# Attention with the query's root mean square factor in the exponential's scale and bias

## The diff under test

The queries are no longer multiplied by their factor ahead of the transposition: GpSimd's L944 goes for the queries (the keys keep it). The sums of squares are stored in another order of heads. Once their power is taken, four DMAs a unit, issued by SyncE, copy the 128 x 4 factors to the partitions on which the score rows lie, each 64 partitions x 2 numbers. VectorE multiplies the negated maximum by the factor, with one new instruction of 128 x 4, and the exponential takes the factor as its scale and the product as its bias. The exponential waits for that product. SyncE's loop is written out, and each unit's DMAs stand in it ahead of a block's window copies.

```diff
@@ ScalarE
-    accum_out=ss[:, u.g, h:h + 1])
+    accum_out=ss[:, u.g, h % 2 * 2 + h // 2:h % 2 * 2 + h // 2 + 1])
...
-    s.wait_ge(maxed, u.n + 1)
+    s.wait_ge(scaled, u.n + 1)
     for i in range(4):
         ex = nc.scalar.activation(pr[:, u.g, i, :], score_b[:, i * P:(i + 1) * P], ACT.Exp,
-                                  bias=nmax[:, u.g, i:i + 1], accum_out=den[:, u.g, i:i + 1])
+                                  bias=bias[:, u.g, i:i + 1], scale=scale[:, u.g, i:i + 1], accum_out=den[:, u.g, i:i + 1])
@@ VectorE
     nc.vector.tensor_reduce(nmax[:, u.g, :], score_b[:, :].rearrange("p (i c) -> p i c", c=P), AX.X, ALU.max,
                             negate=True).then_inc(maxed, 1)
+    v.wait_ge(q_scale[u.g], u.j * (B * 64) + u.b * 64 + 64)
+    v.wait_ge(maxed, u.n + 1)
+    nc.vector.tensor_tensor(bias[:, u.g, :], nmax[:, u.g, :], scale[:, u.g, :], ALU.mult).then_inc(scaled, 1)
...
-    v.wait_ge(q_chain, u.n * 2 - 3)
+    v.wait_ge(q_ready, u.n - 1)
@@ SyncE
+    def spread(j, b, g):
+        n = j * UNITS + (b * HKV + g)
+        sp.wait_ge(q_rms, n + 1)
+        if n >= HKV:
+            sp.wait_ge(exped, n - HKV + 1)
+        for w in range(2):
+            for hh in range(2):
+                sp.dma_start(scale[hh * BLK:(hh + 1) * BLK, g, 2 * w:2 * w + 2],
+                             ss[w * BLK:(w + 1) * BLK, g, 2 * hh:2 * hh + 2]).then_inc(q_scale[g], 16)
...
+    for j in range(TPB):
+        for b in range(B):
+            for g in range(HKV):
+                spread(j, b, g)
+                if g == HKV - 1:
+                    window(j, b)
@@ GpSimd
-    normalise(m1[:, u.g], m2[:, u.par], ss[:, u.g], q_chain, u.n, q_ready)
+    nc.gpsimd.tensor_tensor(m1[:, u.g], m1[:, u.g], m2[:, u.par], ALU.add).then_inc(q_ready, 1)
+    nc.gpsimd.tensor_tensor(ss[:, u.g], ss[:, u.g], k.mhalf[:, 0:G], ALU.pow).then_inc(q_rms, 1)
```

More of the change, by code:

```diff
@@ L529, in attention_block @@
         qT = sbuf(ctx, nc, "qT", [P, 2, 2, G, BLK], F16)
+        scale = sbuf(ctx, nc, "scale", [P, HKV, 4], F32)
         nmax = sbuf(ctx, nc, "nmax", [P, HKV, 4], F32)
+        bias = sbuf(ctx, nc, "bias", [P, HKV, 4], F32)
         den = sbuf(ctx, nc, "den", [P, HKV, 4], F32)
@@ L548, in attention_block @@
         k_window, v_window = ([sem(f"{x}_window{b}") for b in range(B)] for x in "kv")
-        q_chain, k_chain, q_ready, k_ready = (sem(s) for s in ("q_chain", "k_chain", "q_ready", "k_ready"))
+        k_chain, q_ready, k_ready, q_rms, scaled = (sem(s) for s in ("k_chain", "q_ready", "k_ready", "q_rms", "scaled"))
+        q_scale = [sem(f"q_scale{g}") for g in range(HKV)]
         q_turn, k_turn, q_hi, k_hi, v_hi, q_lo, k_lo, v_lo = (
@@ L756, in steps @@
                         for h in range(G):
-                            r = nc.scalar.activation(sq[:, u.par, h], bk[:, h * DH:(h + 1) * DH], ACT.Square, accum_out=ss[:, u.g, h:h + 1])
+                            r = nc.scalar.activation(sq[:, u.par, h], bk[:, h * DH:(h + 1) * DH], ACT.Square, accum_out=ss[:, u.g, h % 2 * 2 + h // 2:h % 2 * 2 + h // 2 + 1])
                         r.then_inc(q_sq, 1)
@@ L905, in _ @@
             def _(sp):
-                def window(j, b, first, last):
+                def spread(j, b, g):
[7 more added lines that the diff above has]
+                                         ss[w * BLK:(w + 1) * BLK, g, 2 * hh:2 * hh + 2]).then_inc(q_scale[g], 16)
@@ L908, in window @@
+                def window(j, b):
                     tile = j * B + b
-                    if not last:
+                    if j < TPB - 1:
                         sp.wait_ge(k_lo, tile + 1)
-                        if not first:
+                        if j:
                             sp.wait_ge(scored, tile * HKV - HKV)
-                        sp.dma_start(kslots[:, slot(b, j + 1), :, :, 0:BLK].rearrange("p s l h c -> p (s l) h c"),
-                                     kslots[:, slot(b, j), :, :, P:P + BLK].rearrange("p s l h c -> p (s l) h c")).then_inc(k_window[b], 16)
+                        sp.dma_start(kT[:, b, (j + 1) % 2, :, :, 0:BLK], kT[:, b, j % 2, :, :, P:P + BLK]).then_inc(k_window[b], 16)
@@ L916, in window @@
                     sp.wait_ge(v_lo, tile + 1)
-                    if not first:
+                    if j:
                         sp.wait_ge(ctx_done, tile * HKV - HKV)
-                    sp.dma_start(vwin[BLK:P, b], vslots[0:BLK, slot(b, j)].rearrange("p s l c -> p (s l) c")).then_inc(v_window[b], 16)
-                    sp.dma_start(vwin[0:BLK, b], vslots[BLK:P, slot(b, j - 1)].rearrange("p s l c -> p (s l) c")).then_inc(v_window[b], 16)
+                    sp.dma_start(vwin[BLK:P, b], vown[0:BLK, b, j % 2]).then_inc(v_window[b], 16)
@@ L923, in _ @@
+                    sp.dma_start(vwin[0:BLK, b], vown[BLK:P, b, (j + 1) % 2]).then_inc(v_window[b], 16)
                 sp.wait_ge(zeroed, B)
                 sp.wait_ge(x_added, B)
-                for b in range(B):
-                    window(0, b, True, False)
-                with sp.Fori(1, TPB - 1) as j:
+                for j in range(TPB):
                     for b in range(B):
-                        window(j, b, False, False)
-                for b in range(B):
-                    window(TPB - 1, b, False, True)
+                        for g in range(HKV):
+                            spread(j, b, g)
+                            if g == HKV - 1:
+                                window(j, b)
```

## The program it belongs to

```python
q = _rms_norm(q, qn_w)              # y * rsqrt(mean(y*y) + eps) * (1 + w)
k = _rms_norm(k, kn_w)
q = q * cos + _rotate_half(q) * sin
k = k * cos + _rotate_half(k) * sin
q = q * Dh ** (-0.5)
scores = jnp.einsum('bhgtd,bhkd->bhgtk', qg, k)
scores = jnp.where(mask[None, None, None], scores, jnp.finfo(jnp.float32).min)
att = jax.nn.softmax(scores, axis=-1).astype(x.dtype)
ctx = jnp.einsum('bhgtk,bhkd->bhgtd', att, v)
return out @ Wo.T
```

## Baseline

| what | value |
|---|---|
| time, median of 3 runs | 664.89 us (663.8 to 666.37) |
| the profiled execution's own time, its span | 666.71 us, 664.9 us |
| PE busy | 589.6 us (89%) |
| DVE busy | 543.0 us (82%) |
| ACT busy | 415.0 us (62%) |
| POOL busy | 467.2 us (70%) |

### One profiled run, no edit

How to read it: one execution, slowest core, us unless ns; L and a number is a source line. 1 busy time by engine, 2 the same in 40 slices (tenths; PEclk the granted TensorE clock), 3 DMA queues, 4 the chain that set the end, 5 groups by cost and what they waited for, 6 DMA issues and landing times. The chain is left out here.

```text
span 664.9 us, 13749 instructions
## 1 busy us (share of the span) xinstructions
PE 589.6 (89%) x4376; PEld 405.9 (61%) x4376; DVE 543.0 (82%) x984; ACT 415.0 (62%) x1547; POOL 467.2 (70%) x432
## 2 busy tenths in 40 slices
PE   3869899778999999999999999999998787887893
PEld 1335656546777777777776777777777544554561
DVE  5885554567888888988888888888897599999997
ACT  3423344566787777777777787787777364555542
POOL 2998200779788888888888888888886256575750
PEclk9989999999999999999999999999999999989896
DMA  8899700011001001001001001100000000000001
GB/s 299 180 166 128 96 0 1 0 26 25 10 17 25 8 16 24 8 16 24 8 16 24 8 16 24 23 6 18 16 0 17 3 7 1 1 32 0 33 1 63
DMA packets 26600, 22.97 MB, mean 35 GB/s; under 512 B 16336, under 2 KB 21712, under 8 KB 26448
## 3 DMA queue, kind: packets, MB, share of 16 engines
q1 hardware_dynamic: 23696, 14.27, 8.3%
q0 software_dynamic: 2880, 8.39, 8.2%
HBM read 22.92 MB, written 2.10 MB: 38 GB/s over the span
## 5 line engine op out<-in xcount | busy, mean ns | idle before, releaser
L952 POOL TENSOR_TENSOR pr<-pr,rden 128x512 f32<-128x512 f32 x64 | 66.7, 1042 | 51.8 <-DVE rden L860 51.8
L617 PE MATMUL outb<-wo,cT 128*128 128x256 f16 x768 | 94.5, 273 | 2.5 <-DVE cT L824 2.3
L757 ACT ACTIVATE sq<-proj 128x128 bf16<-128x128 f32 x256 | 67.4, 278 | 45.3 <-PE proj L602 45.3
L602 PE MATMUL proj<-wq,xnT 128*128 128x512 f16 x384 | 93.5, 379 | 0.6 <-PEq L274 0.6
L770 ACT ACTIVATE pr<-score_k,nmax 128x128 f32<-128x128 f32 x256 | 91.8, 392 | 3.0 <-DVE nmax L834 3.0
L617 PEld LDWEIGHTS outb<-wo,cT 128*128 128x128 f16 x768 | 73.9, 98 | 23.6 <-DVE cT L824 8.9
L941 POOL TENSOR_TENSOR m<-m,l1xn 128x512 f32<-128x512 f32 x64 | 81.4, 1271 | 1.9 <-DVE l1xn L813 1.9
L944 POOL TENSOR_TENSOR m<-m,ss 128x512 f32<-128x512 f32 x64 | 66.6, 1041 | 5.0
L750 ACT ACTIVATE qT<-turn_q 128x512 f16<-128x512 f32 x64 | 38.2, 597 | 43.5 <-PE turn_q L673 43.5
L942 POOL TENSOR_TENSOR ss<-ss,mhalf 128x4 f32<-128x4 f32 x64 | 65.2, 1019 | 0.0
L770 ACT ACTIVATION_READ_ACCUMULATOR pr<-score_k,nmax 128x1 f32 x256 | 59.4, 232 | 0.0
(11 more groups left out here) (160 smaller groups left out, 1449.0 us busy)
## 6 DMA issues: line engine op xcount, KB each, us to landing
vwin<-vown SPq DMA_DIRECT2D x32, 128.0 KB, 2.3
x_sb<-in_x SPq DMA_DIRECT2D x4, 512.0 KB, 8.6
wq<-in_wq POOLq DMA_DIRECT2D x4, 512.0 KB, 7.6
wo<-in_wo POOLq DMA_DIRECT2D x4, 512.0 KB, 10.4
wf<-in_wf POOLq DMA_DIRECT2D x4, 512.0 KB, 13.4
kT<-kT SPq DMA_DIRECT2D x14, 128.0 KB, 2.6
x<-x_sb SPq DMA_DIRECT2D x3, 512.0 KB, 2.9
gu_raw<-in_wgu SPq DMA_DIRECT2D x2, 704.0 KB, 6.4
```

The lines of the kernel that those rows point to most:

```text
L602: mm = e.matmul(bk[:, :], k.xnT[:, xs, kd, tokens(u)], w[:, ws, kd, cols], start=(kd == 0 and i == 0), stop=(kd == KD - 1 and i == 2))
L617: mm = e.matmul(out_b[u.b][:, 0:D], cT[:, cs, h].rearrange("p w q -> p (w q)"), k.wo[:, ws, u.g * G + h, :], start=(u.g == 0 and h == 0 an ...
L757: r = nc.scalar.activation(sq[:, u.par, h], bk[:, h * DH:(h + 1) * DH], ACT.Square, accum_out=ss[:, u.g, h:h + 1])
L952: nc.gpsimd.tensor_tensor(pr[:, u.g], pr[:, u.g], rden[:, u.g].unsqueeze(2).broadcast_to([P, 4, P]), ALU.mult).then_inc(normed, 1)
```

## Timing with the edit

Change in run time: +2.7%.

The changed kernel takes 683.02 us, median of four runs (681.05 to 685.36), against 664.5 us for the kernel before (663.8 to 666.37): a ratio of 1.0274, 95% interval 1.0236 to 1.0312. It is slower by about 18.5 us. Its profiled execution took 685.36 us, with a span of 683.6 us.

What follows compares the result with a forecast made beforehand. The prediction took TensorE's matmuls to bound the steady part, with nearly no gain there. It summed 664.9 us - 2.5 (filling) + 1 (emptying) = 663.4 us, range 656 to 670.

Steps and rivals of the forecast that it cites:

- TensorE sets the pace: Steady part of attention: TensorE's matmuls are busy 97.04 us of 100, against 87.50 on VectorE and 85.57 on GpSimd.
- GpSimd's multiplications bring nearly nothing in the steady part: Steady part: removing 64 multiplications, 66.6 us of GpSimd, hardly reaches the end, as GpSimd is not the limit.
- The change adds one small VectorE instruction a unit to the chain: Each unit, between maximum and exponential: one added VectorE instruction, on an engine with 12% idle.
- The product's price: New VectorE instruction: 0.25 us a unit with its wait for the maximum, or 16 us over 64 units.
- VectorE's small addition is held up by GpSimd and will be cheaper: VectorE's 128 x 4 addition, 0.66 us on average, may give back as much as the new instruction takes.
- The filling gives back 2.5 us: Pipeline's filling, GpSimd busiest at 15.71 us of 20: two or three multiplications leave the path, about -2.5 us.
- The emptying costs about 1 us: Pipeline's emptying: the longer chain adds 0.25 us in each of three or four units, about +1 us.
- The DMAs have time enough: The DMAs that copy the factors have two steps of about 6 us each to land.
- The way to the other side: Strongest slower case: product held up 0.66 us, VectorE about 98 us in 100, 0.15 us gaps, 673 us; slower's chance 0.16.

## Afterwards

### Why the prediction was wrong

The prediction said 663.4 us, a small gain or none, in a range of 656 to 670; the kernel took 683.02 us. The main cause of the loss is the exponential's scale. Read from memory, one number per partition, it lengthens each of the 256 exponentials from 0.392 to 0.479 us. The kernel before with nothing added but a scale of ones in memory took 678.69 us against 664.33, with exponentials of 0.483 us: most of the loss, without any of the rest of the change.

In the points below a unit is one key head's work in one block of tokens; a block is four units, counted 0 to 3, and the us of a unit run from its scores to those of the next. Times of units and blocks are averages over units 8 to 55 of the 64; durations of instructions are averages between 200 and 500 us.

- **TensorE sets the pace, and GpSimd's multiplications bring nearly nothing in the steady part.** Right about the multiplications: without them, the product and the scale operand, but with the DMAs, the kernel took 665.28 us against 664.33, ratio 1.0003 (0.9974 to 1.0032), though 66 us of GpSimd's work were gone. The pace is not TensorE's own in every unit. The prediction put TensorE's wait for the exponentials where the key's copy stands ahead of them on ScalarE, which is unit 3. In the kernel before every one of these waits in units 8 to 55, 0.25 to 0.32 us, is for unit 2's exponentials, whose maximum comes late on VectorE, behind the rotation of the keys.
- **The change adds one small VectorE instruction a unit to the chain.** This is the step that failed. The list of what is added left out the exponential itself, whose instruction count does not change and whose form does. Four of them a unit at +0.087 us are +0.35 us of ScalarE's time, right ahead of the next scores. The profile before already showed TensorE waiting for the exponential 16 times in 390 us, once in each block, so in unit 2 there was no slack. In unit 3 there was hardly any: its exponentials ended 0.20 us ahead of the next scores, those of unit 2 0.15. With the scale operand alone units 2 and 3 grow by 0.32 and 0.31 us, a block from 24.25 to 24.90 us. Units 0 and 1 grow by 0.03 us or less; their exponentials still end 0.59 us ahead of the next scores. The prediction went by averages of the engines, TensorE 97% busy and VectorE 12% idle, and not by the units in which nothing was to spare.
- **The product's price.** Estimated at 0.25 us with its wait; the instruction alone takes 0.415 us on average. Alone it lengthens a block by 0.03 us. On top of the scale it costs 0.38 us a block, 24.90 to 25.28, all in unit 2, or about 6 us over sixteen blocks (an estimate; the times, 683.02 us with it and 680.12 without, differ by 2.9 us and spread over 4 to 6 us each). The two do not add. The lighter GpSimd lets VectorE start the maximum of unit 2 0.36 us sooner, which pays for the product. With longer exponentials the keys' squares, behind them on ScalarE, come 0.36 us later; VectorE waits for them ahead of that maximum, and the gain is gone.
- **VectorE's small addition is held up by GpSimd and will be cheaper.** Right: with the product but the exponentials as before it fell from 0.66 to 0.16 us, and that of the keys from 0.70 to 0.33; in the kernel after they take 0.16 and 0.29. When an addition starts matters too: with the scale of ones alone, and all of GpSimd's multiplications in place, they took 0.46 and 0.29.
- **The filling gives back 2.5 us.** From the first query projection to the first scores the kernels take 13.12 us before and 12.98 after: 0.14 us. The keys' transposition, which waited 1.25 us for GpSimd, now waits 0.15; but the first scores then wait 2.46 us for the keys' low half where it was 1.50, as the keys' copy stands behind a unit's squares on ScalarE. And the next three scores, which wait for exponentials, wait 1.79, 1.79 and 2.65 us where it was 1.43, 1.43 and 2.29. From the first scores to those of the ninth unit 48.27 us became 50.88.
- **The emptying costs about 1 us.** From the scores of the eighth unit from the end to the last ones 38.73 us became 41.91, 3.2 us more; with the scale of ones alone it is 40.50.
- **The DMAs have time enough.** Right: they land 1.8 us after their issue (median), no wait of VectorE between 150 and 560 us names them, and with them and neither of the two suspects the time is that of before.
- **The way to the other side: the new instruction held up for 0.66 us, VectorE filled to 98 us in 100, a gap in every unit, 673 us.** The sign was right, the mechanism was not: VectorE's load fell from 87.50 to 81.30 us in 100, and the gaps lie in two units of four.

Two statements of the Trainium skill bear on this. The page "ScalarE: Activation LUTs", section "What ACT_TABLE_LOAD costs", says that each `[128,1]` operand given by pointer adds about 93 ns to an activation. The trace agrees: 0.392 to 0.479 us is 87 ns for the second such operand, the scale beside the bias. The page "SBUF — State Buffer", section "Who interferes with whom", says that a VectorE operation on two tensors that both lie in SBUF contends with GpSimd's reads. The trace agrees for GpSimd's additions: of the 64 products, 59 start while one runs, and at the median they end 0.02 us after it; they take 0.21 to 1.22 us, and the other five 0.16 to 0.20. It does not for GpSimd's power of 128 x 4: two products that started in its midst took 0.16 us.

What is left: from the first scores to the last the kernel after takes 18.2 us more, and its profiled span is 18.6 us longer. Units 8 to 55 hold 12.4 of the 18.2 us, the eight units ahead of them 2.6 and those behind 3.2. The 1.4 us that it loses after the last scores and the 0.9 us that it gains ahead of the first were not taken apart.

### What to carry to other kernels

Moving a multiplication into an activation's scale is not free where the scale is read from memory: price the changed form of an instruction, not only the instructions that come or go. Read the slack of a chain from each kind of step in a period, not from the mean of the period; here the exponentials of two units in four ended 0.95 us ahead of the next scores, and those of the other two 0.15 and 0.20. Before work is taken off an engine, look for who waits for it: taking 66 us off GpSimd left the time at 665.28 us against 664.33, while the longer exponentials put in their place stood right ahead of TensorE's next scores.

### What the runs showed of the hardware

- A scale read from memory, beside a bias read from memory, lengthens a 128 x 128 exponential by 0.087 to 0.091 us (from 0.392 to 0.479 in the changed kernel, to 0.483 with a scale of ones). The accumulator's read behind it stays at 0.23 us.
- A VectorE instruction of 128 x 4 can take from 0.16 to 1.22 us, by what GpSimd does at the time. Started during a GpSimd addition it ends with it: 59 products did, at the median 0.02 us after the addition. The power of 128 x 4 on GpSimd (1.02 us) does not hold it up: three products that started during it took 0.16 to 0.20 us.
- 256 more DMAs of 512 bytes in pieces of 8 bytes, together with 66 us less of GpSimd's work, left the time where it was: 665.28 us against 664.33. The one without the other was not run.
